# Head variances as rows by column-tiled matmuls, and their factors spread by row-tiled matmuls into four banks

## What was changed

The squares of four chunks now lie side by side. Four matmuls, each on its own 32 output columns of the array, sum one chunk each with weights that have 1/128 in column `g` and zero elsewhere; over four such groups row `32q + g` of `pV` collects the variances of chunk `4g + q`. Square root and reciprocal work on 128 x 512. To spread the factors, four matmuls on 32 rows of the array each pick row `g` of their part and write it to all partitions of one of four banks. The last variance group moves behind the first block of the second loop, the first spread behind its second block. `cn` now shares memory with two of the square buffers, and ScalarE begins a tile only after the previous tile's `cn` has been read. The diff of the last stage (a blank line left out):

```diff
@@ -1307,12 +1308,13 @@
         hid = sb("hid", [P, HIDDEN, NT])
         gate = sb("gate", [P, H, NT])
         o_c = sb("o_c", [P, OSLOTS, NT])
-        sq = sb("sq", [P, 2, NT])
-        sd = sb("sd", [P, CT * SUB])
-        rsd = sb("rsd", [P, CT * SUB])
+        sq = sb("sq", [P, QD, NT])
+        rsd = sb("rsd", [P, NT])
+        to_row = sb("to_row", [P, H // QD, C])
+        of_row = sb("of_row", [P, H // QD])
         ctr = hid
         assert CT == HIDDEN == H
-        cn = sb("cn", [P, 2, NT])
+        cn = sq[:, 2:4]
         og = gate
         lg = sb("lg", [P, 6, SUB, EXPERTS])
         rs = sb("rs", [P, 8, SUB])
@@ -1338,7 +1340,7 @@
         v_fill, v_read = sem("v_fill"), sem("v_read")
         s_fill, s_read = sem("s_fill"), sem("s_read")
         e_fill, e_read = sem("e_fill"), sem("e_read")
-        sq_done, og_done = sem("sq_done"), sem("og_done")
+        sq_done, sq_read, og_done, rows_set = sem("sq_done"), sem("sq_read"), sem("og_done"), sem("rows_set")
         c_read, rsd_ready, r_fill, r_read = sem("c_read"), sem("rsd_ready"), sem("r_fill"), sem("r_read")
         exp_in, exp_done = sem("exp_in"), sem("exp_done")
         mo_done, ms_ready, rms_done = sem("mo_done"), sem("ms_ready"), sem("rms_done")
@@ -1404,6 +1406,10 @@
         @block.gpsimd
         def _(pool):
             nc.gpsimd.memset(eps[:], 1e-5).then_inc(eps_set, 1)
+            nc.gpsimd.memset(to_row[:], 0.0).then_inc(rows_set, 1)
+            pool.wait_ge(rows_set, 1)
+            for g in range(H // QD):
+                nc.gpsimd.memset(to_row[:, g, g:g + 1], 1.0 / D).then_inc(rows_set, 1)
 
         @block.tensor
         def _(pe):
@@ -1421,16 +1427,28 @@
                 last.then_inc(e_fill, 1)
                 EE.up()
 
-                def variance(cc):
-
-                    pe.wait_ge(sq_done, n * CT + cc + 1)
-                    if cc == 0:
+                def variances(g):
+
+                    pe.wait_ge(sq_done, n * CT + QD * g + QD)
+                    if g == 0:
                         pe.wait_ge(v_read, V.at() + 1)
-                    for g in range(SUB):
-                        last = nc.tensor.matmul(pV[:, cc * SUB + g:cc * SUB + g + 1], sq[:, cc % 2, g * P:(g + 1) * P], avg[:], start=True, stop=True)
-                    if cc == CT - 1:
-                        last.then_inc(v_fill, 1)
-                        V.up()
+                    for q in range(QD):
+                        last = nc.tensor.matmul(pV[q * C:(q + 1) * C], to_row[:, g], sq[:, q], start=(g == 0), stop=(g == H // QD - 1), tile_position=(0, q * C))
+                    last.then_inc(sq_read, 1)
+
+                def spread(g):
+
+                    if g == 0:
+                        pe.wait_ge(rsd_ready, n + 1)
+                        pe.wait_ge(e_read, EE.at() + 2)
+                        pe.wait_ge(v_read, V.at() + 1)
+                        pe.wait_ge(s_read, SS.at() + 1)
+                    else:
+                        pe.wait_ge(r_read, n * CT + QD * g)
+                    for q in range(QD):
+                        part = slice(q * C, (q + 1) * C)
+                        last = nc.tensor.matmul((pE[:, 0], pE[:, 1], pV[:], pS[:])[q], of_row[part, g:g + 1].to_broadcast([C, P]), rsd[part], start=True, stop=True, tile_position=(q * C, 0))
+                    last.then_inc(r_fill, 1)
 
                 pe.wait_ge(u_read, n * HIDDEN + 2)
                 for h in range(H):
@@ -1443,29 +1461,28 @@
                     pe.wait_ge(c_read, n * CT + h + 1)
                     nc.tensor.matmul(pU[:, h % 2], cen[:], o_c[:, h % OSLOTS], start=True, stop=True).then_inc(u_fill, 1)
                     U.up()
-                    if h:
-                        variance(h - 1)
-                variance(CT - 1)
+                    if h and h % QD == 0:
+                        variances(h // QD - 1)
                 pe.wait_ge(c_read, n * CT + CT + 2)
                 for m in range(HIDDEN):
+                    if m and m % QD == 0:
+                        spread(m // QD)
                     pe.wait_ge(a_read, A.at() + 1)
                     for k in range(KT):
                         last = nc.tensor.matmul(pA[:, m % 2], w_g[:, k, m], xr[:, slot, k], start=(k == 0), stop=(k == KT - 1))
                     last.then_inc(a_fill, 1)
                     A.up()
+                    if m == 0:
+                        variances(H // QD - 1)
+                        V.up()
                     pe.wait_ge(u_read, n * HIDDEN + m + 1)
                     for k in range(KT):
                         last = nc.tensor.matmul(pU[:, m % 2], w_u[:, k, m], xr[:, slot, k], start=(k == 0), stop=(k == KT - 1))
                     last.then_inc(u_fill, 1)
                     U.up()
-                    if m == 0:
-                        pe.wait_ge(e_read, EE.at() + 2)
-                        pe.wait_ge(rsd_ready, n + 1)
-                    pe.wait_ge(r_read, n * CT + m + 1)
-                    for g in range(SUB):
-                        last = nc.tensor.matmul(pE[:, m % 2, g * P:(g + 1) * P], rsd[:, m * SUB + g:m * SUB + g + 1].to_broadcast([P, P]), ident[:], start=True, stop=True)
-                    last.then_inc(r_fill, 1)
-                pe.wait_ge(r_read, n * CT + CT + 2)
+                    if m == 1:
+                        spread(0)
+                pe.wait_ge(r_read, n * CT + CT)
                 for s in range(SUB):
                     at = slice(s * P, (s + 1) * P)
                     pe.wait_ge(v_read, V.at() + 1)
@@ -1488,7 +1505,8 @@
                     SS.up()
 
             pe.wait_ge(w_in, NW)
-            pe.wait_ge(w_scaled, 5 * KT)
+            pe.wait_ge(w_scaled, 5 * KT + 1)
+            pe.wait_ge(rows_set, 1 + H // QD)
             with pe.Fori(0, TILES // 2) as j:
                 for c in counts:
                     c.enter(j)
@@ -1519,6 +1537,9 @@
             def tile(n, before):
 
                 act.wait_ge(exp_in, n + 1)
+                if before:
+                    act.wait_ge(og_done, n * CT)
+                    act.wait_ge(r_fill, n * (H // QD))
                 nc.scalar.activation(lg[:, 1], lg[:, 0], ACT.Exp).then_inc(exp_done, 1)
                 tail = finish(n - 1) if before else None
                 for h in range(H):
@@ -1527,16 +1548,18 @@
                     act.wait_ge(a_fill, n * (HIDDEN + H) + h + 1)
                     nc.scalar.activation(gate[:, h], pA[:, h % 2], ACT.Sigmoid).then_inc(a_read, 1)
                     act.wait_ge(u_fill, n * (HIDDEN + CT) + h + 1)
-                    nc.scalar.activation(sq[:, h % 2], pU[:, h % 2], ACT.Square).then_inc(sq_done, 1)
+                    if before or h >= QD:
+                        act.wait_ge(sq_read, n * (H // QD) + h // QD)
+                    nc.scalar.activation(sq[:, h % QD], pU[:, h % 2], ACT.Square).then_inc(sq_done, 1)
                     nc.scalar.activation(ctr[:, h], pU[:, h % 2], ACT.Copy, scale=ln[:, 0:1]).then_inc(c_read, 1)
-                act.wait_ge(v_fill, n * (1 + SUB) + 1)
-                nc.scalar.activation(sd[:], pV[:, 0:CT * SUB], ACT.Sqrt, bias=eps[:]).then_inc(v_read, 1)
+                act.wait_ge(sq_read, n * (H // QD) + H // QD)
+                nc.scalar.activation(rsd[:], pV[:], ACT.Sqrt, bias=eps[:]).then_inc(v_read, 1)
                 for m in range(HIDDEN):
                     act.wait_ge(a_fill, n * (HIDDEN + H) + H + m + 1)
                     act.wait_ge(u_read, n * HIDDEN + m + 1)
                     nc.scalar.activation(hg[:, m % 2], pA[:, m % 2], ACT.Gelu_apprx_tanh).then_inc(a_read, 1)
                 for s in range(SUB):
-                    act.wait_ge(v_fill, n * (1 + SUB) + 1 + s + 1)
+                    act.wait_ge(v_fill, n * SUB + s + 1)
                     nc.scalar.activation(dn[:, s], pV[:, 0:HID], ACT.Copy).then_inc(v_read, 1)
                     act.wait_ge(mo_done, n * SUB + s + 1)
                     act.wait_ge(v_read, n * (1 + SUB) + 1 + s + 2)
@@ -1623,12 +1646,13 @@
                 if before:
                     finish(n - 1)
                 dve.wait_ge(v_read, n * (1 + SUB) + 2)
-                nc.vector.reciprocal(rsd[:], sd[:]).then_inc(rsd_ready, 1)
+                nc.vector.reciprocal(rsd[:], rsd[:]).then_inc(rsd_ready, 1)
                 dve.wait_ge(c_read, n * CT + CT + 2)
                 for m in range(HIDDEN):
-                    dve.wait_ge(r_fill, n * CT + m + 1)
-                    TT(cn[:, m % 2], ctr[:, m], pE[:, m % 2], ALU.mult).then_inc(r_read, 1)
-                    dve.wait_ge(r_read, n * CT + m + 3)
+                    if m % QD == 0:
+                        dve.wait_ge(r_fill, n * (H // QD) + m // QD + 1)
+                    TT(cn[:, m % 2], ctr[:, m], (pE[:, 0], pE[:, 1], pV[:], pS[:])[m % QD], ALU.mult).then_inc(r_read, 1)
+                    dve.wait_ge(r_read, n * CT + m + 1)
```

(2 more changed lines are left out.)

## The computation

```python
mu = out.mean(-1, keepdims=True)
var = out.var(-1, keepdims=True)          # over the 128 channels of one head
o = (out - mu) * jax.lax.rsqrt(var + 1e-05) * ln_g + ln_b
g = jax.nn.sigmoid(x @ Wg.T).reshape(Bb, Ss, H, DV)
o = (o * g).reshape(Bb, Ss, H * DV)
s = o @ Wo.T
...
dense_out = _rms(_gelu_tanh(dense_in @ w_gate) * (dense_in @ w_up) @ w_down, rn_post1)
moe_out = ...   # 8 experts of width 128, all computed, two weighted by the router
return x + s * _silu(_rms(dense_out + moe_out, rn_post))
```

## Where the time went without the edit

| | us |
|---|---|
| median of three runs | 5859.92 (5857.15 to 5867.79) |
| profiled execution, its own time | 5852.96 |
| profiled execution, span | 5851.2 |
| TensorE (PE) busy | 4801.0 (82%) |
| VectorE (DVE) busy | 3935.1 (67%) |
| ScalarE (ACT) busy | 2071.8 (35%) |

### Its profile

One profiled execution on the slowest core, in us unless ns is written; L12 is line 12 of the kernel. 1 busy time (PEld: TensorE's weight loads), 2 busy tenths in 40 slices (PEclk: granted clock), 3 DMA queues, 4 the chain that ended last, 5 costly groups with the idle time before them and its releaser, 6 DMA issues. The chain is left out here.

```text
span 5851.2 us, 104353 instructions
## 1 busy us (share of the span) xinstructions
PE 4801.0 (82%) x31348; PEld 3534.5 (60%) x31348; DVE 3935.1 (67%) x10759; ACT 2071.8 (35%) x3423; POOL 2105.1 (36%) x3081
## 2 busy tenths in 40 slices
PE   2678778777738888888888888888859999999998
PEld 1244334334337777777777777777746666666666
DVE  3588888888848888888888888888833333333334
ACT  2567666676712222222222222222221333223331
POOL 0100000000047887878878787787820000000000
PEclk9889889888869999999999999999979999999999
DMA  0377776777755545555455554555530111001100
GB/s 29 113 159 154 142 146 159 148 140 156 156 137 155 157 148 164 156 155 157 148 164 153 158 157 147 165 156 155 158 129 22 44 44 44 13 31 43 44 29 4
DMA packets 903614, 693.29 MB, mean 118 GB/s; under 512 B 741776, under 2 KB 798240, under 8 KB 894752
## 3 DMA queue, kind: packets, MB, share of 16 engines
q1 hardware_dynamic: 903456, 691.22, 44.1%
HBM read 440.93 MB, written 250.13 MB: 118 GB/s over the span
## 5 line engine op out<-in xcount | busy, mean ns | idle before, releaser
L426 PE MATMUL pj<-xnT,w 128*128 128x512 f32 x2048 | 893.1, 596 | 26.8 <-DMA hmask<-in_mask 16.4
L648 DVE SCALAR_TENSOR_TENSOR acc<-raw,ph,acc 128x2048 f32<-128x2048 f32 x288 | 671.7, 2351 | 109.4 <-ACT acc L528 102.4
L426 PEld LDWEIGHTS pj<-xnT,w 128*128 128x128 f32 x2048 | 390.6, 192 | 508.5 <-issue 470.4
L888 POOL TENSOR_TENSOR ST<-ST,dect 128x1024 f32<-128x1024 f32 x252 | 595.1, 2362 | 271.2 <-DMA dect<-scr_dec 271.2
L1197 DVE SCALAR_TENSOR_TENSOR Nb<-Eb,own,Nb 128x32 f32<-128x32 f32 x2560 | 571.7, 248 | 63.5
L1194 DVE SCALAR_TENSOR_TENSOR Eb<-Nb,own,Eb 128x32 f32<-128x32 f32 x2048 | 510.9, 249 | 18.1
L935 POOL MEMSET Es<- 128x512 f32 x1 | 0.5, 525 | 1450.7 <-POOLq L254 1450.7
L1101 PE MATMUL Wb<-kq,ST 128*128 128x64 f32 x4064 | 481.9, 272 | 1.1 <-DMA kq<-scr_kqw 1.1
L1101 PEld LDWEIGHTS Wb<-kq,ST 128*128 128x128 f32 x4064 | 474.2, 192 | 1.3 <-issue 1.3
L440 PE MATMUL pg<-kqs 128*32 128x128 f32 (+1 forms) x4160 | 189.7, 349 | 322.2 <-ACT gsb L480 316.8
L961 ACT ACTIVATE Erow<-Tb 128x256 f32<-128x256 f32 x256 | 98.4, 384 | 923.1 <-DVE Es L1246 923.1
(11 more groups left out here) (231 smaller groups left out, 9891.2 us busy)
## 6 DMA issues: line engine op xcount, KB each, us to landing
dect<-scr_dec SPq DMA_DIRECT2D x252, 512.0 KB, 3.9
scr_tab<-tabs SPq DMA_DIRECT2D x32, 3328.0 KB, 16.5
tabt<-scr_tab SPq DMA_DIRECT2D x64, 1664.0 KB, 8.0
scr_kqw<-kqs SPq DMA_DIRECT2D x32, 2080.0 KB, 12.3
kq<-scr_kqw SPq DMA_DIRECT2D x129, 512.0 KB, 6.2
prod<-scr_gram SPq DMA_DIRECT2D x2064, 9.0 KB
phir<-scr_phi SPq DMA_DIRECT2D x64, 512.0 KB
scr_o<-o SPq DMA_DIRECT2D x128, 256.0 KB, 2.2
```

Of the source, the lines that this page charges most:

```text
L426: last = nc.tensor.matmul(pj[:, n], w[:, hh, k, ORDER[j]], xnT[:, k, t0:t0 + NT], start=(k == 0), stop=(k == KT - 1))
L648: ins = STT(out, raw[:, slot, k:k + SEQ], ph[:, hh, TAPS * which + k:TAPS * which + k + 1], out, ALU.mult, ALU.add)
L888: TT(part, part, dect[:, half], ALU.mult).then_inc(decayed, 1)
```

## Measured

New time over old: 0.9773, so faster.

The changed kernel takes 5726.95 us (median of four runs, 5724.77 to 5729.03) against 5858.53 us before: the ratio is 0.9773, with a 95% interval of 0.9756 to 0.979, so 131.6 us less. In a second comparison it took 5721.99 us against 5858.13 us, ratio 0.9772 (0.9759 to 0.9786).

A forecast was written before the change was run, and what follows sets the result against it. TensorE was taken to set the pace: about 21 us per tile removed, less ScalarE and VectorE costs, net 19 to 20 us, times eight tiles about 155 us, giving 5705 us, range 5675 to 5760.

The forecast's parts named there:

- TensorE bounds both loops, and the old variances and spreads were all on its path: Head loop and hidden-block loop: TensorE sets the pace, the old matmuls costing about 14.4 us + 14.4 us = 28.8 us per tile.
- The four tiled matmuls of a group overlap: Variance and spread groups: the four tiles overlap; if run one after another, 3.4 us per group and nothing saved.
- A group costs 0.9 to 1.0 us: Each group of four tiled 512-column matmuls costs some 0.9 to 1.0 us; eight groups are 7.6 us per tile.
- ScalarE gives back 1 to 2 us, VectorE 0.6 us per tile of tokens: ScalarE's bursts in the head loop cost perhaps 1 to 2 us; TensorE waits some 0.6 us for VectorE after the later first spread.
- The larger reciprocal is hidden: Between last variances and first spread: reciprocal grows from 553 ns to at most 4.4 us, nearly hidden behind three 1.72 us matmul pairs.
- The wait for the last factor at the second loop's end goes: End of the hidden-block loop: the wait for the last factor goes; no size given.

## Review

### Why the prediction was right, and where its terms were off

The forecast was 5705 us (5675 to 5760) and faster; measured were 5726.95 us. Of the 155 us promised, 131.6 us came.

- **TensorE bounds both loops, and the old variances and spreads were all on its path.** Right. Before, they cost 0.89 to 0.90 us per turn of either 16-turn loop, 28.6 us per tile of 512 tokens, with TensorE never idle between them. The forecast had 28.8 us.
- **The four tiled matmuls of a group overlap.** Right, and this is the main cause of the outcome. With the same 32 matmuls per tile of tokens on the full array, and all else as changed, the kernel took 5864.68 us, ratio 1.0013 to the kernel before: the whole gain is gone. With the variances alone on the full array it took 5793.28 us, with the spreads alone 5792.29 us, so each kind brings 65 to 71 us.
- **A group costs 0.9 to 1.0 us.** This is the term that was mis-sized. It was taken as little more than one matmul's two passes, 0.86 us. Measured are 1.19 us for column-tiled and 1.27 us for row-tiled groups. The forecast's own evidence of the overlap pointed higher: matmuls of an earlier stage took 37 ns a pass of 128 columns on row tiles and 58 ns on column tiles, against 107 ns on the full array, and 3.43 us in these proportions is 1.19 us and 1.86 us. (The 107 ns stand in no row of that stage; they are a quarter of a full-array pass of 512 columns.) About 0.1 us is lost on either side, where full-array matmuls meet tiled ones: the next start comes 1.81 to 1.82 us after four full-array passes began instead of 1.72. Within a group of row tiles the second passes start 0.53 us after the first ones instead of 0.43, in a group of column tiles 0.45 us. Eight groups make 9.8 us per tile instead of 7.6, or 18 us of the 23 us that are missing. With full-array matmuls in the same place the delays on both sides are not there (1.72 us to the next start ahead of them and behind them). The Trainium skill, in "TensorEngine Tiling (Array Packing)", under Tiling Modes, Key Properties, says that a change of the tiling mode drains TensorE; by that rule a group pays twice, going in and coming out, and the trace agrees, with 0.09 us in and 0.10 us out.
- **ScalarE gives back 1 to 2 us, VectorE 0.6 us per tile of tokens.** The sum was somewhat low, and of ScalarE's part the larger place was missed. TensorE's new waits show 19.2 us of idle time in all, 2.4 us per tile. Counted by the starts of the matmuls they cost 3.0 us per tile, as a wait delays the next start by more than the idle time shown, and the block behind it may take 0.10 us more: 1.60 us (1.34 us idle) for ScalarE's last copy at the start of the second loop, 0.94 us (0.88 us idle) in seven of eight tiles for a square that ScalarE makes late, after the previous tile's last activation (1.06 us between two table loads of 1.28 us), and 0.55 us (0.28 us idle) for VectorE's first hidden block, where the forecast had 0.6. The first wasn't named in the forecast: it stood in the code before too, but the last variances, then ahead of it, covered it, and the change moved them behind the next block. With the wait behind the next block and the last variances the kernel took 5710.45 us beside 5721.99 us of the changed kernel.
- **The larger reciprocal is hidden.** Right. It takes 3.35 us instead of 0.55 us, under the estimate of at most 4.4 us, and the first spread doesn't wait for it.
- **The wait for the last factor at the second loop's end goes.** Right: 6.9 us of idle time in eight tiles before, 0.86 us each and 1.1 us by the starts, and none after. The forecast gave it no price.

The sum with measured terms, all by starts: 28.6 + 1.1 - 9.8 - 3.0 = 16.9 us per tile of tokens, and the stage shows 135.0 / 8 = 16.9 us. No run isolated why the second passes of a row-tiled group come 0.53 us after the first. The same 0.10 us shows in the trace of the kernel before, in an earlier stage's group of 32 row-tiled passes of 128 columns: the second four start 0.21 us after the first four, the following ones 0.11 us apart.

### What to carry to other kernels

Where a float32 matmul uses a quarter of the array's rows or output columns, give it 512 columns to stream and put four side by side; whether they overlap can be read from an earlier stage's tiled matmuls, and one group between full-array work should be priced at its own time (1.0 to 1.1 us here) plus 0.1 us for going in and 0.1 us for coming out. Price waits by the starts of the matmuls around them, not by the idle time alone. When filler work is taken off the bounding engine, look at every wait behind it: a wait that cost nothing may be covered by just that work, and moving it to its real consumer was worth nearly a tenth of the gain here (11.5 of 131.6 us).

### What the runs showed of the hardware that was not expected

- The overlap of the float32 tiles was not complete: four tiled matmuls of 512 columns took 1.07 us from the row group's first start to the next full-array start, and the column group 0.99 us, against 3.43 us on the full array, 3.2 and 3.5 times faster; with the delay ahead of the group and behind it, 2.7 and 2.9 times. The Trainium skill, in "TensorE: Matmul & The Clock Gate", Part 3, under Measured speedup vs the span model, has 3.07 times for four row tiles of 512 columns, which lies between the 3.2 and the 2.7 times of the row tiles here.
- Four row tiles writing whole banks of 128 partitions at once cost hardly more than four column tiles that share one bank: 1.27 against 1.19 us.
- VectorE's reciprocal of 128 x 512 took 3353 ns, and of 128 x 64 before 553 ns: 6.25 ns per column, where a multiplication of 128 x 512 took 0.68 us, 1.3 ns per column.
